# A recurrent and feed-forward layer on eight cores: signs of w2's last quarter kept in memory, a third pass closed in place, projection stores moved to GpSimd

**Trace summary.** The page is one execution under the profiler, slowest core; times in us unless marked ns, Lnnn a source line. Parts: engine busy times, 40 slices in busy tenths (PEclk is TensorE's granted clock), DMA queues, the critical chain, the costliest instruction groups (busy, mean ns, idle before and its releaser), DMA issues.

```text
span 1555.3 us, 20035 instructions; the slowest of 8 cores (1543.5 to 1555.3 us)
## 1 busy us (share of the span) xinstructions
PE 1346.5 (87%) x6978; PEld 650.2 (42%) x6978; DVE 997.6 (64%) x886; ACT 855.0 (55%) x746; POOL 73.5 (5%) x112
## 2 busy tenths in 40 slices
PE   2799899999999999997999878239999999999706
PEld 1344454443333333342448766224444444444302
DVE  6852557269999999936888655785335455402335
ACT  5642446269999989826657675893232232223231
POOL 1110001000000000001100010000010010010000
PEclk9899999999999999998999998559999999999958
DMA  9966567346655556489658675446457676579998
GB/s 307 332 221 204 209 214 271 98 147 205 209 186 203 194 187 213 122 203 189 170 143 196 171 167 159 135 177 230 152 184 283 221 266 247 216 193 307 286 247 253
DMA packets 109810, 323.40 MB, mean 208 GB/s; under 512 B 9600, under 2 KB 34176, under 8 KB 86480
## 3 DMA queue, kind: packets, MB, share of 16 engines
q1 hardware_dynamic: 56496, 224.41, 43.9%
q0 software_dynamic: 25280, 55.65, 15.5%
q10 hardware_dynamic: 27936, 42.07, 7.4%
HBM read 283.56 MB, written 56.62 MB: 219 GB/s over the span
## 4 chain that ended last, share of the span: by engine, by line
PE 50%; DMA 15%; issue 14%; DVE 10%; ACT 8%; SPq 2%; ACTq 1%; POOL 0%; DVEq 0%; POOLq 0%
PE pm L1188 21%; PE pm L1017 12%; DMA zb<-S2sc 6%; PE pm L1101 5%; DVE d L821 4%; PE pm L1086 3%; DMA row<-S1sc 2%; PE pm L1167 2%; PE pm L1064 2%; DMA w1f<-w1blk 1%; PE pm L1125 1%; DMA WoB<-Wo 1%; DMA S1sc<-ev 1%; DVE d L829 1%; DVE ev L721 1%
## 5 line engine op out<-in xcount | busy, mean ns | idle before, releaser
L1188 PE MATMUL pm<-sg,k2T 128*128 128x512 bf16 x2048 | 447.6, 382 | 45.3 <-ACT sg L688 43.9
L1017 PE MATMUL pm<-sl,k1T 128*128 128x512 bf16 x2048 | 465.1, 383 | 17.6 <-ACT k1T L519 17.6
L1188 PEld LDWEIGHTS pm<-sg,k2T 128*128 128x128 bf16 x2048 | 201.3, 98 | 291.2 <-issue 53.3
L1017 PEld LDWEIGHTS pm<-sl,k1T 128*128 128x128 bf16 x2048 | 195.4, 99 | 284.5 <-issue 68.8
L688 ACT ACTIVATE sg<-w2f 128x2048 bf16<-128x2048 f32 x62 | 118.2, 1907 | 237.0 <-PE pm L1188 223.3
L952 DVE TENSOR_REDUCE aw<-w2f 128x1 f32<-128x2048 f32 x64 | 145.7, 2285 | 141.7 <-DMA w2f<-w2blk 141.7
L466 ACT ACTIVATE sl<-w1f 128x2048 bf16<-128x2048 f32 x64 | 121.6, 1900 | 16.6 <-DMA w1f<-w1blk 9.4
L1167 PE MATMUL pm<-WoB,yfB 128*128 128x256 bf16 x1024 | 119.3, 280 | 12.3 <-DMA WoB<-Wo 9.2
L1101 PE MATMUL pm<-xnT_ow,WgB 128*128 128x512 bf16 x512 | 116.2, 385 | 1.2 <-DVE yfB L935 1.2
L1167 PEld LDWEIGHTS pm<-WoB,yfB 128*128 128x128 bf16 x1024 | 102.5, 101 | 27.5 <-issue 13.2
L714 DVE TENSOR_REDUCE aw<-w1f 128x1 f32<-128x2048 f32 x48 | 108.7, 2265 | 0.1
(11 more groups left out here) (110 smaller groups left out, 1252.9 us busy)
## 6 DMA issues: line engine op xcount, KB each, us to landing
w1f<-w1blk SPq DMA_DIRECT2D x80, 1024.0 KB, 5.5
w2f<-w2blk SPq DMA_DIRECT2D x64, 1024.0 KB, 6.0
S1sc<-ev ACTq DMA_DIRECT2D x128, 256.0 KB, 3.5
row<-S1sc SPq DMA_DIRECT2D x32, 1024.0 KB, 8.0
w2f<-w2blk POOLq DMA_DIRECT2D x16, 1024.0 KB, 10.3
xt<-x_sh POOLq DMA_DIRECT2D x8, 1024.0 KB, 6.4
WgB<-Wg POOLq DMA_DIRECT2D x16, 512.0 KB, 6.5
WoB<-Wo POOLq DMA_DIRECT2D x8, 1024.0 KB, 17.1
```

What stands on the lines that cost most here:

```text
L1017: m = e.matmul(bank(n % 4), k1T[:, k * TOWN + t * 128:k * TOWN + (t + 1) * 128], sl_of(ib)[:, k * 512:(k + 1) * 512], start=(k == 0), stop ...
L1188: m = e.matmul(bank(t), k2T[t][:, ic * 128:(ic + 1) * 128], sg2[q % 4][:, c * 512:(c + 1) * 512], start=(ic == 0), stop=(ic == 63))
```

**Timings so far.**

| What | Value |
|---|---|
| Time, median of 3 runs | 1562.19 us (1560.06 to 1562.74) |
| The profiled execution | 1556.84 us, span 1555.3 us |
| TensorE, VectorE, ScalarE, GpSimd busy | 87%, 64%, 55%, 5% |
| DMA over the span | 323.40 MB, mean 208 GB/s |
| Projection groups begin, product with w2 begins | 818.55 us, 1051.00 us |
| `w2f<-w2blk` on SyncE's queue, 1024.0 KB | 6.0 us to landing (median) |
| `w2f<-w2blk` on GpSimd's queue, 1024.0 KB | 10.3 us |
| `WoB<-Wo` on GpSimd's queue, 1024.0 KB | 17.1 us |
| `ssc<-sev` on ScalarE's queue, 256.0 KB (880 to 1051 us) | 3.3 us |

**Task.**

```python
xn = layernorm(x)                                  # x: (4, 2048, 2048) float32
# branch s: recurrence, gate, projection
p = xn @ Wx; B, C, d = p[..., :128], p[..., 128:256], p[..., 256:]
gate = sigmoid(xn @ Wg + bg)                       # Wg: (2048, 2048)
delta = softplus(d[..., :, None] + B[..., None, :])
h = exp(delta_t * A) * h + delta_t**2              # over the sequence
y = einsum('blhn,bln->blh', h, C)
s = ((y[..., None] + xg * Dp) * gate) @ Wo         # Wo: (2048, 2048)
# branch g: two layers with weights reduced to their signs
def bit_linear(x, w, b):
    x_q = round_to_8_bit(x / rms(x) * dim**-0.5)   # scale per row: 127 / max|x|
    return x_q @ (sign(w) * mean(abs(w))).T + b
g = silu(bit_linear(gelu(bit_linear(xn, w1, b1)), w2, b2))   # w1: (8192, 2048), w2: (2048, 8192)
out = x + s * g
```

**Change tried.**

- The blocks of w2's last quarter are loaded once, one after every third block of passes 1 to 3. ScalarE computes their signs into `sgk` and stores them to memory as bfloat16 (`sgsc`); in pass 4 GpSimd loads them, 0.5 MB each, straight into the ring `sg2`.
- Pass 3 is not spilled: its 8 tiles stay in `zb8` and are closed there. All silus follow after ScalarE's last sign. The rings for s and x have 7 tiles instead of 4, and stores follow the loads by 4 tiles instead of 3.
- The stores of the projection are issued by GpSimd, between its loads of Wo.
- Wo lies in memory in 8 contiguous blocks; the first half of b1 is loaded before the last blocks of w1's product, and some row steps stand earlier between the gate's.

```diff
-    Wo_hbm = dram("Wo", [D, D], F32)
+    Wo_hbm = dram("Wo", [8, 128, 16 * 256], F32)
...
+    sg_hbm = dram("sgsc", [16, 128, 2048], BF16, "Internal")
...
-    ROW_DVE = [0] + [2 * c for c in range(1, 16)]
-    ROW_ACT = [0, 1, 3, 6, 8, 8, 10, 14, 18, 20, 22, 24, 24, 28, 32, 36]
+    ROW_DVE = [0, 1, 2, 4, 7, 10] + [2 * c for c in range(6, 16)]
+    ROW_ACT = [0, 1, 2, 3, 6, 8, 10, 14, 18, 20, 22, 24, 24, 28, 32, 36]
...
 
-    WO_GELU = {(3, 1): (5, 6), (3, 3): (7, 8), (4, 1): (14, 15), (4, 3): (16, 17), (5, 1): (23, 24), (5, 3): (25, 26)}
+    WO_GELU = {(3, 0): (5,), (3, 1): (6,), (3, 2): (7,), (3, 3): (8,), (4, 0): (14,), (4, 1): (15,), (4, 2): (16,),
...
@@ -145,18 +147,13 @@
 
 
     ORDER2 = []
-    for q in range(64):
-        ORDER2.append((q, True, q < 48))
-        if 16 <= q < 48 and q % 2:
-            ORDER2.append((48 + (q - 16) // 2, False, True))
-    SIGNS2 = [sum(s for _, s, _ in ORDER2[:i + 1]) for i in range(len(ORDER2))]
-    SUMS2 = [sum(a for _, _, a in ORDER2[:i + 1]) for i in range(len(ORDER2))]
-    PLACE2 = {q: i for i, (q, sign, _) in enumerate(ORDER2) if sign}
-    LAST_SUM = max(i for i in range(len(ORDER2)) if ORDER2[i][2])
-
-    def sums_upto(q):
-
-        return [i for i in range(PLACE2[q] + 1) if ORDER2[i][2]]
+    for q in range(48):
+        ORDER2.append(q)
+        if q % 3 == 2:
+            ORDER2.append(48 + (q - 2) // 3)
+    PLACE2 = {q: i for i, q in enumerate(ORDER2)}
+    SIGNS2 = [sum(q < 48 for q in ORDER2[:i + 1]) for i in range(64)]
+    KEPT2 = [sum(q >= 48 for q in ORDER2[:i + 1]) for i in range(64)]
 
     def f2_tile_end(db, t):
         return 8 * (16 * db + 15) + t + 1 if db < 3 else 8 * 60 + 4 * (t + 1)
...
@@ -232,11 +229,11 @@
         al2B = sb("al2B", 207 * KB, 128, F32)
         zb8 = [sb(f"zb8_{i}", (126 + 2 * i) * KB, 512, F32) for i in range(8)]
 
+        sgk = [sb(f"sgk{i}", (110 + 4 * i) * KB, 2048, BF16) for i in range(2)]
+
         zb = [sb(f"zb{i}", at * KB, 512, F32) for i, at in enumerate((110, 112, 114, 116, 122, 124))]
-        sin = [sb(f"sin{i}", (126 + 2 * i) * KB, 512, F32) for i in range(4)]
-        xin = [sb(f"xin{i}", (134 + 2 * i) * KB, 512, F32) for i in range(4)]
-        sin8 = [sb(f"sin8_{i}", (6 + 2 * i) * KB, 512, F32) for i in range(8)]
-        xin8 = [sb(f"xin8_{i}", (22 + 2 * i) * KB, 512, F32) for i in range(4)]
+        sin = [sb(f"sin{i}", at * KB, 512, F32) for i, at in enumerate((6, 8, 10, 12, 14, 16, 2))]
+        xin = [sb(f"xin{i}", at * KB, 512, F32) for i, at in enumerate((18, 20, 22, 24, 26, 28, 4))]
 
         pm = ctx.enter_context(nc.psum_tensor("pm", [128, 4096], F32))
         pmb = pm.bitcast(BF16)
...
+            return w2_in[i % 3], 16 * (i // 3 + 1)
+
+        def z_turn(v):
+
+            return v if v < 16 else v - 8
+
+        def z_place(v):
+            return zb8[v - 16] if 16 <= v < 24 else zb[z_turn(v) % 6]
...
@@ -381,6 +369,12 @@
                         e.wait_ge(resum1, RESUMS1[i - 3])
                 e.dma_start(out=w1f[i % 3][:], in_=w1_hbm[q]).then_inc(w1_in[i % 3], 16)
 
+            def b1_load(c):
+                e.dma_start(out=b1B[:, c * 2048:(c + 1) * 2048], in_=b1B_hbm[:, c * 2048:(c + 1) * 2048]).then_inc(row_in[c], 16)
+
+            e.wait_ge(f1_done, BLOCK_END[14])
+            b1_load(0)
+            b1_load(1)
             e.wait_ge(f1_done, 128)
             for i in range(4):
                 e.wait_ge(s1_out[i], 16 * 32)
@@ -389,10 +383,9 @@
             e.wait_ge(resum1, 16)
             for t in range(8):
                 for c in range(4):
-                    if t == 0:
-                        e.dma_start(out=b1B[:, c * 2048:(c + 1) * 2048],
-                                    in_=b1B_hbm[:, c * 2048:(c + 1) * 2048]).then_inc(row_in[c], 16)
-                    else:
+                    if t == 0 and c >= 2:
+                        b1_load(c)
+                    if t >= 1:
                         e.wait_ge(q2_done, 8 * (t - 1) + 2 * c + 2)
                     e.dma_start(out=row[:, c * 2048:(c + 1) * 2048].rearrange("p (b i) -> p b i", b=4),
                                 in_=S1_hbm[t, 4 * c:4 * c + 4].rearrange("b p i -> p b i")).then_inc(row_in[c], 16)
...
@@ -409,34 +402,36 @@
                     b2_load(db + 1)
                 if v == 0:
                     for i in range(8):
-                        e.wait_ge(S2_out[i], 16 * 3)
-                if db < 3:
+                        e.wait_ge(S2_out[i], 16 * 2)
+                    for i in range(2):
+                        e.wait_ge(sgk_out[i], 16 * 8)
+                    e.wait_ge(sgn2, 48)
+                    e.wait_ge(abs2, 64)
+                if v < 16:
                     if v >= 6:
                         e.wait_ge(o_out[v % 6], 16 * (v // 6))
                     e.dma_start(out=zb[v % 6][:], in_=S2_hbm[v]).then_inc(z_in[v % 6], 16)
-                    if v >= 4:
-                        e.wait_ge(ms_done, v - 3)
-                elif v == 24:
-                    e.wait_ge(sgn2, 64)
-                e.dma_start(out=s_place(v)[:], in_=s_hbm[v]).then_inc(s_ready(v)[0], 16)
-                if 4 <= v < 24:
-                    e.wait_ge(ax_done, v - 3)
-                if v == 28:
-                    e.wait_ge(ax_done, 24)
-                e.dma_start(out=x_place(v)[:],
+                if v >= 7:
+                    e.wait_ge(ms_done, v - 6)
+                e.dma_start(out=sin[v % 7][:], in_=s_hbm[v]).then_inc(s_in[v % 7], 16)
+                if v >= 7:
+                    e.wait_ge(ax_done, v - 6)
+                e.dma_start(out=xin[v % 7][:],
                             in_=x_hbm[TOWN + t * 128:TOWN + (t + 1) * 128, db * 512:(db + 1) * 512]
-                            ).then_inc(x_ready(v)[0], 16)
+                            ).then_inc(xf_in[v % 7], 16)
 
             def store_out(v):
                 e.wait_ge(ax_done, v + 1)
                 e.dma_start(out=out_hbm[(v % 8) * 128:(v % 8 + 1) * 128, (v // 8) * 512:(v // 8 + 1) * 512],
-                            in_=zb[v % 6][:]).then_inc(o_out[v % 6], 16)
-
-            for i in range(PLACE2[48]):
+                            in_=z_place(v)[:]).then_inc(o8_out if 16 <= v < 24 else o_out[z_turn(v) % 6], 16)
+
+            for i in range(64):
                 if i >= 3:
                     e.wait_ge(sgn2, SIGNS2[i - 3])
-                    e.wait_ge(abs2, SUMS2[i - 3])
-                e.dma_start(out=w2f[i % 3][:], in_=w2_hbm[ORDER2[i][0]]).then_inc(w2_in[i % 3], 16)
+                    e.wait_ge(abs2, i - 2)
+                    if KEPT2[i - 3]:
+                        e.wait_ge(sgk_set, KEPT2[i - 3])
+                e.dma_start(out=w2f[i % 3][:], in_=w2_hbm[ORDER2[i]]).then_inc(w2_in[i % 3], 16)
                 if i == 8:
                     e.wait_ge(q2_done, 64)
                     for j in range(3):
@@ -444,14 +439,19 @@
                     b2_load(0)
                     b2_load(1)
 
-            for v in range(32):
+            for v in range(28):
                 final_loads(v)
-                if v >= 3:
-                    store_out(v - 3)
-            for v in range(29, 32):
+                if v >= 4:
+                    store_out(v - 4)
+            for v in range(28, 31):
+                final_loads(v)
+            store_out(24)
+            final_loads(31)
+            for v in range(25, 32):
                 store_out(v)
             for b in range(6):
-                e.wait_ge(o_out[b], 16 * (6 if b < 2 else 5))
+                e.wait_ge(o_out[b], 16 * 4)
+            e.wait_ge(o8_out, 16 * 8)
 
 
         @block.scalar
...
                 e.activation(out=sev[u % 3][:], in_=wo_bank(u), func=AF.Copy).then_inc(sev_done, 1)
-                e.wait_ge(sev_done, u + 1)
-
-                p, t = u // 4, 2 * (u % 4)
-                e.dma_start(out=s_hbm[8 * (p // 2) + t:8 * (p // 2) + t + 2, :, 256 * (p % 2):256 * (p % 2) + 256
-                                      ].rearrange("t p c -> p t c"),
-                            in_=sev[u % 3].rearrange("p (t c) -> p t c", t=2)).then_inc(s_out[u % 3], 16)
...
@@ -673,12 +667,18 @@
                         wo_evict(u)
 
 
-            def silu(v):
-                e.wait_ge(fz_done, v + 1)
-                e.activation(out=zb[v % 6][:], in_=zb[v % 6][:], func=AF.Silu).then_inc(si_done, 1)
-
-            for db in range(4):
-                for q in range(16 * db + 3, min(64, 16 * db + 19)) if db else range(2, 19):
+            def keep_signs(m):
+
+                i = PLACE2[48 + m]
+                e.wait_ge(*w2_ready(i))
+                if m >= 2:
+                    e.wait_ge(sgk_out[m % 2], 16 * (m // 2))
+                e.activation(out=sgk[m % 2][:], in_=w2f[i % 3][:], func=AF.Sign).then_inc(sgk_set, 1)
+                e.wait_ge(sgk_set, m + 1)
+                e.dma_start(out=sg_hbm[m], in_=sgk[m % 2][:]).then_inc(sgk_out[m % 2], 16)
+
+            for db in range(3):
+                for q in range(16 * db + 3 if db else 2, min(48, 16 * db + 19)):
```

(135 more changed lines are left out.)

**After the run.** Faster: a run takes 1.6% less time than it did.

The changed kernel takes 1537.38 us at the median of 4 runs (1535.69 to 1540.77), beside 1562.47 us for the kernel before (1560.06 to 1566.66). The ratio is 0.984, with a 95% interval of 0.982 to 0.9861. It is 25 us faster; 62 were forecast. All ratios here compare executions in the faster of a program's two states; of the medians further down, 1538.13 and 1523.97 us each take in one execution in the slow state and are 1535.33 and 1523.05 us without it.

What follows compares the result with a forecast made beforehand. ScalarE and VectorE carry most load in the projection stretch, with waits for Wo and a store; DMA, not TensorE, ends the last pass. 1562 - 47 (last pass) - 15 (projection stretch) = 1500 us, range 1482 to 1518.

Steps and rivals of the forecast that it cites:

- GpSimd's issues as free: Projection stretch: GpSimd is nearly idle, so the DMA issues moved to it were taken to cost nothing.
- the stretch with the projection: 818 to 1051 us: contiguous Wo gives about 10 us, moved stores and earlier b1 some 5 more; 15 in the sum.
- the last stretch: Last pass of w2: ready signs, fewer spills and reloads, and uncoupled silus move the end from 1555 to 1508, 47 us.
- TensorE's 43.9 us of waiting for signs: Last pass of w2: ScalarE's last signs stand behind silus waiting for reloads; after the change TensorE should run through.
- transfers and not TensorE would end last: End of the last pass: DMA ends near 1508 us, TensorE alone would end at 1488 us.
- what is left to move in the last stretch: After 1390 us: about 32 MB at 259 to 305 GB/s, 105 to 124 us, ending near 1508 us.
- the row with 327.8 us: Passes of w2: 48 blocks in 327.8 us, 6.83 each, so 16 more would end TensorE at 1051 + 437 = 1488 us.
- the other side: Rival: late sign loads stop TensorE and GpSimd's stores stall ScalarE by 10 us; 1566 us; slower was given 0.03.
- The other half of that rival: Last pass: sign loads queue behind final loads, stopping TensorE some 3.5 us per block, 16 x 3.5; slower given 0.03.
- 10 of the 20.3 us: Projection stretch: the chain waits 20.3 us for one strided Wo load; contiguous Wo should give back about 10 us.
- the stores of the signs cost nothing: Added sign writes, 8.4 MB, fall into a stretch at 65% DMA use with TensorE at full clock: no cost.

Runs made afterwards that it cites:

- 1538.13: The changed kernel with block 60 multiplied for all 8 tiles in order, only blocks 61 to 63 tile by tile: 1538.13 us, ratio 0.9839.

**Why the gain was less than half of what was predicted.**

**The main cause of the measured outcome** is the new form of w2's last pass, set back by one place in GpSimd's order. With the w2 part alone (kept signs, third pass closed in place, silus behind the last sign) the kernel took 1523.97 us beside 1563.13 us before: that is 39 us of gain. With everything it took 1537.38 us. When nothing but one load of Wo was moved behind four stores of the projection, it took 1522.35 us. The step of the prediction that failed is the one that took GpSimd's issues as free: it forecast 15 us less for the stretch with the projection, and the runs had 16 more there, some 31 of the 37 us that were missed. The rest lies in the last stretch, which brought 37 us instead of 47; these are medians over the cores of one execution, so that they do not add up exactly.

**Right: what bounded the last pass, and that TensorE would be freed.** The prediction said that TensorE's 43.9 us of waiting for signs would go, because ScalarE's last signs stood behind silus. It waits 11.9 us after. The stretch from the first w2 matmul to the end fell from 503.6 to 466.8 us, 37 us where 47 were forecast.

**Right: that transfers and not TensorE would end last.** On six of the eight cores of the changed kernel the chain of waits ends through stores and reloads; on the slowest core and one other it ends through TensorE, on the slowest with a gap of 10.22 us in it. That gap was not what counted: with the longest wait for signs halved the ratio to the kernel before stayed at 0.9839. With 6.6 MB of loads of x left out on top of that, the kernel took 1527.63 us beside 1567.46, or 0.9742: 15 us less, 10 of them in the last stretch, and the slowest core's chain of waits ended in TensorE's work.

**Mis-sized: what is left to move in the last stretch.** The prediction took 32 MB from 1390 us on, which is 339 us after the first w2 matmul, at 259 to 305 GB/s, and set the end near 1508: 118 us, so 271 GB/s, and 457 us from the first w2 matmul to the end. On the slowest core of the changed kernel 339 us after the first w2 matmul is 1406 us, and from there to the end at 1537 us it moved:

```profile
DMA packets 16901, 34.53 MB, mean 264 GB/s; under 512 B 1896, under 2 KB 1896, under 8 KB 16891
```

34.53 / 0.264 is 131 us, 13 more. By an estimate from these figures, 9 of the 13 come from the 2.5 MB that the prediction had too few and 3 to 4 from the rate. The rate lies in the range that was given, near its lower end. The window of before with 305 GB/s had w2 blocks of 8 KB per partition among its loads; what is left after is mostly tiles of 2 KB per partition, 256 KB each. The Trainium skill's page "DMA: Bandwidth & Descriptors", section "Bandwidth", has small transfers slower than large ones; no run here separates the two kinds. A second slip lies beside it and did not enter the sum: the row with 327.8 us holds 1508 matmuls, which are 47.1 blocks of 32, not 48. At the 6.96 us per block of that row TensorE alone needs 445 us for 64 blocks and not 437.

**Left out: from when the transfers can run.** The prediction let them run at full rate from 1390 us. But no tile is closed, and no buffer comes free, before the mean of |w2| has been round through memory; its store alone took 18.8 us on the slowest core. The first tile was closed 345 us after the first w2 matmul at the median of the cores, and on the slowest core the DMA engines were busy for 79% and moved 172 GB/s from 1400 to 1425 us. With the mean sent 16 us sooner (median of the cores) the first tile closed 12 us sooner, yet the ratio stayed at 0.9839. That does not clear the late start, since in the same run the last store of signs, for which the loads of the closing wait, landed after 6.8 to 15.4 us on six cores instead of 2.6 to 2.8, and the loads began 6 us later; from their start to the end the cores took 144.9 us instead of 154.3. How much a start without that price would bring was not run and stays open.

**Not foreseen, and small: a stop that the order of blocks contains.** TensorE takes the last four blocks tile by tile and so needs the signs of all four at once, while the load of the fourth may only start when the block four before it is done, which is that same moment. It waits 8.6 to 11.3 us there, by core. Taking the first of the four in order cut the longest wait from 11.0 to 5.2 us on the slowest core and changed nothing in the time, because the transfers were behind anyway.

**Wrong: GpSimd's issues are not free.** The prediction said that GpSimd is nearly idle and that its issues could be taken as free; from this came a gain of 15 us for the first stretch. GpSimd was indeed 6% busy. But its instructions run in order, and a store stood behind a load that waited 14.77 us for TensorE. ScalarE needed that store's buffer and stood for 17.2 to 19.0 us on each core; the row work stood behind ScalarE. Of the wait on the slowest core, 17.48 us, the store was not yet issued for 6.4 and took 10.96 to land, behind the load of 1 MB and beside two more stores. The stretch took 251.4 us instead of 235.2. With the stores ahead of the load it took 234.3 us, and with the stores back on ScalarE 236.8. The prediction did name stalls of ScalarE through GpSimd's stores as the other side, at 10 us and without a reason; these came, and larger. The other half of that rival, signs that land late and stop TensorE for 3.5 us per block, did not: there are two waits of 11.9 us in all. The Trainium skill's page "DMA: Bandwidth & Descriptors", section "Anatomy of one DMA — SWDGE (gpsimd) path", has it that a semaphore wait is served by the issuing sequencer before dispatch, not by the DMA engines; by that rule a transfer whose data are ready still waits behind another's condition, and the trace agrees: the three stores are issued at 867.01 us, directly after the load.

**Wrong: that a wait in the chain is a gain.** The prediction took 10 of the 20.3 us that the chain spent on one load of strided Wo as won. The load did become faster, 12.7 us at the median instead of 17.1. But with the stores on ScalarE in both, the kernel with contiguous Wo, early b1 and new row steps took 1523.72 us and the one without them 1523.97. In the first the chain's longest waits are 17.64 and 20.96 us for row data, in the second 20.57 us for Wo. Why the row data come later there was not isolated; the traces are in agreement with 1 MB loads that collide when both are quick to be issued, and that is only argued. Nor was it tried what each of the three pieces does alone.

**Right: the stores of the signs cost nothing.** They fall into the first three passes of w2, and there TensorE is busy throughout (window, length, busy us of TensorE, its weight loads, VectorE, ScalarE, GpSimd, then granted clock, DMA share, GB/s):

```profile
1067.00:1395.00 328.00, 328.00 (x1512) 148.28 (x1511) 147.30 (x72) 120.57 (x70) 10.34 (x19) 0.99 0.72 246
```

Only the last of them has a condition tied to it: the loads of the closing wait until it has landed, which in the changed kernel is quick, 2.6 to 2.7 us on every core.

**What to carry to other kernels.**

Before a transfer is moved to an idle engine, write down every condition that stands ahead of it in that engine's order, and who needs the buffer that it sets free: an engine's busy share says nothing about this. The same care is due to a small transfer that is moved ahead: with the mean sent sooner, the store of the last signs landed later and the loads behind it began 6 us later. Time that an engine waits in one place of the chain is worth at most what the next limit leaves, so count bytes over rate for the stretch, with the volume and the rate of the transfers that remain. Whether a gap of the last engine matters is settled by closing the gap, not by seeing it in the chain.

**What the runs showed of the hardware.**

The store of the mean of |w2|, 512 bytes as 4 from each of 128 partitions, landed after 14.6 us before the change, after 18.8 us in the changed kernel and after 16.5 us when it was issued sooner, each on the slowest core; over all cores it was 13.0 to 15.7, 11.5 to 20.1 and 7.2 to 16.5 us. In that last run the slowest core's own DMA engines were only 25% busy from 1375 to 1400 us, so that its own traffic does not explain the time:

```profile
1375.00:1400.00 25.00, 25.00 (x117) 11.36 (x116) 2.11 (x2) 3.71 (x2) 2.15 (x4) 1.00 0.25 24
```

The Trainium skill's page "DMA: Bandwidth & Descriptors", section "Anatomy of one DMA — SWDGE (gpsimd) path", gives a fixed cost of about 2 us for a transfer issued by GpSimd; for this one the slowest cores measured 7 to 9 times as much, and the measurement decides. A store of 512 KB that ScalarE issued 4.9 us after it in the same run took 15.3 us as well, while it took 2.6 to 2.8 us where the store of the mean was issued later. What makes the small store so slow was not tried.
